# Expert weights split on GpSimd during the attention, and a longer lag of the exponentials

## The chip, the cores and the metric

One Trainium2 chip, all 8 cores, one program per core without exchange between them. Two cores share a batch of 2048 tokens, each owning 1024. The metric is the device time of the slowest core in microseconds.

## The reference, cut to what matters

Four batches of 2048 tokens with 256 features, one transformer layer with two post-norms:

```
x = layernorm(x + attention(x))          # 16 heads of 16
x = layernorm(x + ffn(x))

attention, per head, blocks of 32 tokens:
    low   = mean(Q block) . mean(K block) * 0.25
    chosen = top 512 of the 64 x 64 blocks (the diagonal band always)
    hi    = exp(Q K * 0.25 - row max over the chosen blocks), times V
    rest  = 32 * exp(low - row max) for blocks not chosen, times mean V
    out   = (hi + rest, brought to one maximum) / their sums

ffn:
    p = softmax(x . router + bias); the best two of 16 get weights c
    routed = sum over e < 15 of c[e] * (silu(x gate[e]) * (x up[e])) down[e] + c[15] * x
    shared = (silu(conv3(x)) * (x shared_up)) shared_down
    return routed + shared
```

All 15 experts are computed for every token; their weights c decide what is added.

## The kernel before, in words

The program has three blocks of instructions, one behind the other, with all engines meeting at each border: `prepare` (projections, search for the chosen blocks), `attend` (line 601) and `ffn` (line 1179).

**`attend`.** A head is 32 tiles. For each tile there are two passes. The first (`product`, L1040) makes masked scores of 128 queries by 512 keys, and VectorE takes the maximum of two such tiles at a time (`pair_max`, L917). When a head's maxima are done (`mfull`, L921), GpSimd rounds them (L827 to L831), TensorE spreads them to rows (`shift`, L1068), ScalarE copies that (L869), GpSimd subtracts it from the mask rows (L840), and SP stores the result into the operand `qa` by eight transfers (`store_shift`, L759), the first two of which the first score of the head waits for. The second pass (`score`, L1056) then gives the scores less their maxima with keys on the partitions, ScalarE takes the exponential (L895) and TensorE multiplies by V (L1080). A loop over steps fixes the order on each engine: at a step, tile `step` has its first pass and tile `step - LAG` its second; `LAG = TILES + 12` is 44. The last head's second pass therefore runs alone for 44 tiles. `fold_at` puts the end of a head's sum 8 steps into the next head's second pass, on TensorE (L1096) and VectorE (L927 to L932). Two tokens of the neighbour's half (the halo, for the convolution) are attended by a chain of small steps at fixed places behind the last product (`HALO_MAX` to `HALO_VAR`). GpSimd per head: mask expansion (L817), rounding, shift, a copy of maxima. SP per head: shift store, operands and masks of later heads, and the gate and up weights of one expert (L804, L805) into `gu_w`; in the last eight heads also a tile of x (L808).

**`ffn`.** Two chunks of 512 tokens, 16 items each: 15 experts and the shared network. All products run as three float16 products (high x high, high x low, low x high), so each weight has to be split into a high and a low half. In the first chunk ScalarE writes the high half and the scaled weight (L1345, L1346 for gate and up, L1353, L1354 for down), GpSimd subtracts (L1292, L1297), three and two experts ahead of TensorE. Per item: TensorE makes gate and up (`up`, L1656), ScalarE applies silu (L1373), VectorE multiplies (`h`, L1529), ScalarE rounds (L1361), GpSimd makes the low half (L1310), TensorE multiplies by the down weights two items later (L1693 to L1695), VectorE adds with the token's weight (`add_y`, L1537). At the front of a chunk stand: residual sum (L1430), statistics (L1418, L1423), root (L1318), normalisation (L1412), transposes (L1604 or L1611), router (L1619), softmax and choice of experts (`front_c`, `front_d`, L1475 to L1519). Chunk 1's front is laid between the items 3 to 12 of chunk 0. `x1` holds the normalised tokens, `comb` the weights.

Of the kernel before, what the change touches and what calls it, by code (L numbers as in the profile page):

```python
# [23 lines left out]
P = 128  # L24
# [19 lines left out]
MASK_K = MASK_Q = 2.0 ** 15  # L44
VW = 32
# [40 lines left out]
def prepare(nc, t, scr, keep):  # L86

    with ExitStack() as ctx:
# [13 lines left out]
        search = sb("search", [P, S_ALL])  # L102
# [8 lines left out]
        full_q = sb("full_q", [P, 2, CHUNK])  # L111
# [3 lines left out]
        low = sb("low", [P, SEGW])  # L115
        norm = sb("norm", [P, SEGW])
        work = sb("work", [P, SEGW])
        ge = sb("ge", [P, SEGW])
        tie_rank = sb("tie_rank", [P, SEGW])
# [481 lines left out]
def attend(nc, t, scr, keep, att, gu_w, w_in, xin, x_in):  # L601
# [7 lines left out]
    with ExitStack() as ctx:  # L609
# [12 lines left out]
        LAG = TILES + 12  # L622
# [17 lines left out]
        pt_low = sb("pt_low", [P, CHUNK])  # L640
        os_ = sb("os_", [P, 2, QUARTER])
# [24 lines left out]
        subtracted, wide_stored = sem("subtracted"), sem("wide_stored")  # L666
        mask_in = [sem(f"mask_in{k}") for k in range(2)]
# [19 lines left out]
        HALO_V, HALO_COPY, HALO_FOLD, HALO_HEADS, HALO_TOKEN, HALO_VAR = (ALL + r for r in (20, 22, 24, 25, 28, 29))  # L687
# [45 lines left out]
        with nc.Block() as block:  # L733
            @block.sync
            def _(sp):
# [50 lines left out]
                for h in range(HEADS):  # L786
# [24 lines left out]
            def _(pool):  # L811
# [37 lines left out]

                low_max(0)  # L850
# [3 lines left out]
                for h in range(HEADS):  # L854
# [4 lines left out]
                    if h + 2 < HEADS:  # L859
                        low_max(h + 2)  # L860

            @block.scalar
            def _(act):
# [40 lines left out]
                evacuate(HEADS - 1)  # L904
                act.wait_ge(os_ready, HEADS)

            @block.vector
            def _(dve):
# [77 lines left out]

                def halo_variance():
# [6 lines left out]
                for step in range(STEPS):  # L994
# [17 lines left out]
                    if step == HALO_VAR:  # L1012
                        halo_variance()
                normalise(HEADS - 1)
                dve.wait_ge(s1_free, S1["fold", HEADS - 1] + 1)
                dve.wait_ge(var_ready, 1)

# [161 lines left out]
def ffn(nc, t, att, xh, hmv, hflag, identity, out, gu_w, w_in, xin, x_in):  # L1179
# [5 lines left out]
    with ExitStack() as ctx:  # L1185
# [10 lines left out]
        W_UNIT = 64.0  # L1196
        HRING = 3
        GU_AHEAD, DOWN_AHEAD = 3, 2
        down_w = sb("down_w", [INNER, EXPERTS, D])

        sh_w = sb("sh_w", [P, TAPS + 2, D])
        gu_hi, gu_lo = (sb(n, [P, EXPERTS, 2, D], F16) for n in ("gu_hi", "gu_lo"))
        down_hi, down_lo = (sb(n, [INNER, EXPERTS, D], F16) for n in ("down_hi", "down_lo"))
# [4 lines left out]
        eps = sb("eps", [P, 1])  # L1208
# [48 lines left out]
        def gu_part(w, i, experts):  # L1257
            return w[:, i] if i < EXPERTS else experts[:, 0:TAPS + 1]
# [603 lines left out]
```

## Time and profile before

| what | value |
|---|---|
| runs | 613.65, 615.62, 634.64 us; median 615.62 |
| profiled execution | 612.11 us; span of the slowest core, core 6: 610.3 us |
| spans of the cores | 606.5 to 610.3 us |
| busy, share of the span | PE 89%, DVE 81%, ACT 66%, POOL 27% |
| blocks on core 6 | `attend` until 445.7 us, `ffn` from 446.2 us |
| expert stage, 456 to 472 us | 16 us: PE 11.47 busy, DVE 13.32, ACT 11.10, POOL 6.00 |
| expert stage, 490 to 512 us | 22 us: PE 22.00 busy, DVE 17.02, ACT 18.53, POOL 15.77 |
| TensorE's granted clock | 0.955 of full speed over the span; 0.50 from 446 to 456 us |

PE is TensorE, PEld its weight loads, DVE VectorE, ACT ScalarE, POOL GpSimd, SP the engine that issues most transfers. A matmul is drawn longer than the time until the next one may follow it. An idle time in brackets stands before the instruction, with what ended it.

### The profile page before, as it was taken

To read this page: it belongs to the slowest core of one execution; us is meant where nothing else is said; L and a number is where in the kernel's file an instruction comes from. 1 tells how busy PE (TensorE), PEld (TensorE's weight loads), DVE (VectorE), ACT (ScalarE), POOL (GpSimd) and SP (SyncE) were. 2 spreads that over 40 slices of the span, in tenths; PEclk is the share of its full clock that TensorE was granted. 3 is DMA by queue.
4 is the path that set the end of the run, shared out by engine and by line. 5 is a ranking of instruction groups with operands and counts; after the bars stand their busy time and mean duration, and the time that the engine had idled before them with its cause. 6 is when DMAs were issued, how large, how long until landed. Compare 5 with 4: busy or idle time off the path is not lost. (4 is left out here: it accounts for less than half of the span.)

```text
span 610.3 us, 12206 instructions; the slowest of 8 cores (606.5 to 610.3 us)
## 1 busy us (share of the span) xinstructions
PE 544.2 (89%) x4579; PEld 215.1 (35%) x4579; DVE 493.9 (81%) x836; ACT 400.6 (66%) x779; POOL 165.1 (27%) x224
## 2 busy tenths in 40 slices
PE   1967668999999999999999999999947999899993
PEld 0513431122323323232223222323224566466652
DVE  2588879989999999999899989992158787886555
ACT  1533110289899999999899989998756788242222
POOL 8242430210222012211221021102024677333221
PEclk9998995589999999999999999999969899999998
DMA  8332920037447753766457655741040000001000
GB/s 228 121 105 81 131 45 31 18 49 111 78 71 112 119 84 71 97 118 96 81 92 125 93 93 85 115 75 35 1 174 2 2 1 1 0 2 35 0 1 34
DMA packets 33280, 42.87 MB, mean 70 GB/s; under 512 B 8067, under 2 KB 23685, under 8 KB 33094
## 3 DMA queue, kind: packets, MB, share of 16 engines
q1 hardware_dynamic: 32582, 41.46, 36.6%
q10 hardware_dynamic: 640, 0.64, 0.5%
q8 instruction: 36, 0.59, 0.5%
q14 instruction: 22, 0.18, 0.1%
HBM read 33.02 MB, written 6.56 MB: 65 GB/s over the span
## 5 line engine op out<-in xcount | busy, mean ns | idle before, releaser
L917 DVE TENSOR_REDUCE mx<-s 128x1 f32<-128x1024 f32 x256 | 298.9, 1219 | 11.0 <-PE s L1040 8.7
L895 ACT ACTIVATE pt<-s 128x512 f32<-128x512 f32 x512 | 272.7, 600 | 35.8 <-PE s L1056 33.4
L1040 PE MATMUL s<-ka,qa 64*128 64x512 f16 x512 | 169.3, 407 | 5.5 <-DVE mx L917 2.7
L1080 PE MATMUL acc<-pt,v 128*32 128x256 f32 x2048 | 164.3, 393 | 0.8
L1056 PE MATMUL s<-qa,ka 64*128 64x512 f16 x512 | 160.6, 386 | 3.3 <-issue 2.9
L1080 PEld LDWEIGHTS acc<-pt,v 128*32 128x32 f32 x2048 | 40.9, 108 | 98.9 <-ACT pt L895 59.5
L1056 PEld LDWEIGHTS s<-qa,ka 64*128 64x128 f16 x512 | 36.4, 93 | 108.3 <-ACT pt L895 79.3
L827 POOL TENSOR_TENSOR mb<-mfull,down 128x8 f16<-128x8 f32 x16 | 3.5, 221 | 235.2 <-DVE mfull L921 235.2
L1373 ACT ACTIVATE sg<-gu 128x512 f32<-128x512 f32 x32 | 19.1, 596 | 60.3 <-PE gu L1656 59.0
L1310 POOL TENSOR_TENSOR h_lo<-hh,h_hi 128x512 f16<-128x512 f32 x32 | 37.1, 1161 | 72.4 <-ACT h_hi L1361 72.4
L1529 DVE TENSOR_TENSOR hh<-sg,gu 128x512 f32<-128x512 f32 x32 | 22.0, 686 | 36.7 <-issue 32.1
L1537 DVE SCALAR_TENSOR_TENSOR ysum<-yd,comb,ysum 128x256 f32<-128x256 f32 x120 | 49.7, 477 | 1.4 <-PE yd L1695 1.4
L1656 PE MATMUL gu<-x_hi,gu_hi 128*128 128x512 f16 x116 | 44.4, 383 | 2.5 <-DVE hh L1529 2.5
L1040 PEld LDWEIGHTS s<-ka,qa 64*128 64x128 f16 x512 | 35.3, 94 | 27.0 <-DVE mx L917 21.7
L1656 PE MATMUL gu<-x_lo,gu_hi 128*128 128x512 f16 x116 | 44.4, 383 | 0.0
L1656 PE MATMUL gu<-x_hi,gu_lo 128*128 128x512 f16 x116 | 44.3, 382 | 0.0
L1693 PE MATMUL yd<-down_hi,h_hi 128*128 128x256 f16 x120 | 33.0, 275 | 3.3 <-POOL h_lo L1310 3.3
L1694 PE MATMUL yd<-down_lo,h_hi 128*128 128x256 f16 x120 | 32.9, 274 | 0.0
L1695 PE MATMUL yd<-down_hi,h_lo 128*128 128x256 f16 x120 | 32.9, 274 | 0.0
L472 PE MATMUL ps_qk<-gu_w,wk 128*128 128x512 f32 x32 | 17.9, 671 | 12.9 <-DMA bias_qk<-in_bias_qk 12.9
L840 POOL TENSOR_TENSOR em<-em,sh 128x512 f16<-128x512 f16 x16 | 18.6, 1160 | 29.6 <-ACT sh L869 29.6
L383 DVE TENSOR_SCALAR_CACHE_REDUCE maskb<-norm,st 128x512 f16<-128x512 f32 x33 | 24.6, 746 | 1.2
(269 smaller groups left out, 603.8 us busy)
## 6 DMA issues: line engine op xcount, KB each, us to landing
qa<-s_q SPq DMA_DIRECT2D x96, 128.0 KB, 4.4
ka<-s_k SPq DMA_DIRECT2D x96, 64.0 KB, 4.6
qa<-em SPq DMA_DIRECT2D x134, 16.0 KB, 1.8
s_k<-parts SPq DMA_DIRECT2D x8, 256.0 KB, 2.1
s_wide<-em SPq DMA_DIRECT2D x15, 128.0 KB, 5.1
qa<-s_wide SPq DMA_DIRECT2D x30, 64.0 KB, 4.2
gu_w<-in_gate SPq DMA_DIRECT2D x15, 128.0 KB, 4.0
gu_w<-in_up SPq DMA_DIRECT2D x15, 128.0 KB, 4.6
```

Of the source, the lines that this page charges most:

```text
L383: nc.vector.tensor_scalar(maskb[:], norm[:], v, 0.0, ALU.is_ge, ALU.add, accum_out=CNT).then_inc(counted, 1)
L895: nc.scalar.activation(pt[:, tile % PTS], s2[:, entry % RINGS], ACT.Exp, scale=1.0 / SCORE_UNIT).then_inc(s2_free, 1)
L917: nc.vector.reduce_max(mx[:, h % TINY, tq, half:half + 1], s1[:, entry % 2].rearrange("p a k -> p (a k)"), AX_X).then_inc(s1_free, 1)
L1040: mm = nc.tensor.matmul(s1[:, entry % 2, w % 2], qa[0:ROWS, h % 2, kc, tq * P:(tq + 1) * P], ka[0:ROWS, h % 2, kc * CHUNK:(kc + 1) * CHUNK ...
L1056: nc.tensor.matmul(s2[:, entry % RINGS], ka[ROWS:P, h % 2, k * P:(k + 1) * P], qa[ROWS:P, h % 2, k // 4, c * CHUNK:(c + 1) * CHUNK], start ...
L1080: last = nc.tensor.matmul(acc[i * VW:(i + 1) * VW, h % 2], v[:, h, k], probs, start=(k == 0), stop=(k == KT - 1))
L1310: nc.gpsimd.tensor_tensor(h_lo[:, n % HRING], hh[:, n % ITEMS % 2], h_hi[:, n % HRING], ALU.subtract).then_inc(h_lo_ready, 1)
L1537: last = nc.vector.scalar_tensor_tensor(ysum[:, s, j], yd[:, e % 2, j], weight, ysum[:, s, j], ALU.mult, ALU.add)
L1656: last = nc.tensor.matmul(dst, w, x[:, s, a, c0:c0 + CHUNK], start=(i == 0), stop=(i == len(passes) - 1))
L1693: nc.tensor.matmul(yd[:, e % 2, j], h_hi[:, n % HRING, cols], hi, start=True, stop=False)
L1694: nc.tensor.matmul(yd[:, e % 2, j], h_hi[:, n % HRING, cols], lo, start=False, stop=False)
L1695: last = nc.tensor.matmul(yd[:, e % 2, j], h_lo[:, n % HRING, cols], hi, start=False, stop=True)
```

## The change

`LAG` becomes 46. The last halo steps (`HALO_V` to `HALO_VAR`) move two steps on. The down weights are no longer loaded at the start of `ffn` in one transfer but per expert, behind gate and up, into a buffer that exists from the start and that serves as working space of `prepare` before. GpSimd splits each expert's weights in `attend`, behind the shift of a later head, in place: the two float16 halves take the space of the float32 weight. ScalarE's and GpSimd's splits in `ffn` remain for the shared network alone, at items 4 and 6. VectorE adds the residual for 15 of the 16 heads in `attend`, and `ffn` adds the last. ScalarE's function tables are loaded by a one-column activation right behind the use of another (and the root's once at the end of `attend`). The transposes of the first chunk start per tile. In the first chunk the second half of `front_d` and the start of the running sum move behind item 2's product, and item 0 is added behind item 3's.

```diff
-        LAG = TILES + 12
+        LAG = TILES + 14
-        HALO_V, HALO_COPY, HALO_FOLD, HALO_HEADS, HALO_TOKEN, HALO_VAR = (ALL + r for r in (20, 22, 24, 25, 28, 29))
+        RESIDUAL_AT = ALL + 33
+        HALO_V, HALO_COPY, HALO_FOLD, HALO_HEADS, HALO_TOKEN, HALO_VAR = (ALL + r for r in (22, 24, 26, 27, 30, 31))
...
                     if h >= 1:
-                        sp.dma_start(gu_w[:, h - 1, 0], t["gate"][:, h - 1]).then_inc(w_in, 16)
-                        sp.dma_start(gu_w[:, h - 1, 1], t["up"][:, h - 1]).then_inc(w_in, 16)
+                        if h == 1:
+                            sp.wait_ge(out_stored, 16 * 3)
+                        for dst, src in ((gu_w[:, h - 1, 0], t["gate"]), (gu_w[:, h - 1, 1], t["up"]), (down_w[:, h - 1], t["down"])):
+                            sp.dma_start(dst, src[:, h - 1]).then_inc(w_in[(h - 1) % 2], 16)
...
+                def split(i, w, scaled):
+                    halves = w.bitcast(F16)
+                    hi, lo = halves[..., 0:D], halves[..., D:2 * D]
+                    nc.gpsimd.tensor_scalar(scaled, w, W_UNIT, None, ALU.mult).then_inc(split_done, 1)
+                    pool.wait_ge(split_done, 3 * i + 1)
+                    nc.gpsimd.tensor_copy(hi, scaled).then_inc(split_done, 1)
+                    pool.wait_ge(split_done, 3 * i + 2)
+                    nc.gpsimd.tensor_tensor(lo, scaled, hi, ALU.subtract).then_inc(split_done, 1)
+                    pool.wait_ge(split_done, 3 * i + 3)
+                def split_expert(e):
+                    pool.wait_ge(w_in[e % 2], 16 * 3 * (e // 2 + 1))
+                    split(2 * e, gu_w[:, e], scaled[:])
+                    split(2 * e + 1, down_w[:, e], scaled[:, 0])
...
                     shift(h)
                     if h + 2 < HEADS:
                         low_max(h + 2)
+                    if h >= 2:
+                        split_expert(h - 2)
+                split_expert(EXPERTS - 1)
...
                 evacuate(HEADS - 1)
+                nc.scalar.activation(neg[:], identity[:, 0:1], ACT.Sqrt)
...
+                def residual():
+                    dve.wait_ge(x_in, 16 * (OWN_T // P))
+                    dve.wait_ge(s1_free, S1["fold", HEADS - 2] + 1)
+                    for c in range(QCH):
+                        x = xin[:, c].rearrange("p j (h d) -> p j h d", h=HEADS)[:, :, 0:HEADS - 1]
+                        a = att[:, 0:HEADS - 1, c * 4:(c + 1) * 4].rearrange("p h j d -> p j h d")
+                        nc.vector.tensor_tensor(x, x, a, ALU.add).then_inc(residual_done, 1)
...
+                def preload(function):
+                    nc.scalar.activation(next(spare), eps[:], function)
                 def root(var, ready, done, count, s):
+                    preload(ACT.Sqrt)
                     act.wait_ge(ready, count)
                     nc.scalar.activation(std[:, s], var, ACT.Sqrt, bias=eps[:, 0:1]).then_inc(done, 1)
+                    if count > 1 or s:
+                        preload(ACT.Silu)
...
                 def front_exp(ch):
+                    preload(ACT.Exp)
                     act.wait_ge(logit_ready, ch + 1)
                     nc.scalar.activation(prob[:], prob[:], ACT.Exp).then_inc(exp_done, 1)
+                    preload(ACT.Silu)
...
-                        if ch == 0 and e + GU_AHEAD < ITEMS:
-                            split_gu(e + GU_AHEAD)
-                        if ch == 0 and e + DOWN_AHEAD < ITEMS:
-                            split_down(e + DOWN_AHEAD)
+                        if ch == 0 and e == SHARED_GU_AT:
+                            split_shared(0)
+                        if ch == 0 and e == SHARED_DOWN_AT:
+                            split_shared(1)
...
-                for i in range(GU_AHEAD):
-                    split_gu(i)
                 front_ln(0, 0)
...
                 def front_a(ch, s, base):
-                    dve.wait_ge(x_in, 16 * (OWN_T // P))
-                    a = att[:, :, ch * TJ:(ch + 1) * TJ].rearrange("p h j d -> p j h d")
-                    nc.vector.tensor_tensor(x1[:, s].rearrange("p j (h d) -> p j h d", h=HEADS),
-                                            xin[:, s].rearrange("p j (h d) -> p j h d", h=HEADS), a, ALU.add).then_inc(seq, 1)
+                    x = xin[:, s, :, (HEADS - 1) * HD:]
+                    nc.vector.tensor_tensor(x, x, att[:, HEADS - 1, ch * TJ:(ch + 1) * TJ], ALU.add).then_inc(seq, 1)
...
                             front_c(0, routed)
-                            front_d(0, 0, 0)
                         if ch == 0 and e == 1:
                             halo_columns()
-                        if e == 0:
-                            dve.wait_ge(x1_ready, ch + 1)
+                            rest = front_d(0, 0, 0)
+                            next(rest)
+                        if ch == 0 and e == 2:
+                            next(rest, None)
+                        if e == (0 if ch else 2):
+                            dve.wait_ge(x1_ready, (ch + 1) * TJ)
...
-                        if ch or e >= 2:
+                        if ch == 0 and e == 3:
+                            add_y(0, 0)
+                        if ch or e >= 3:
                             add_y(*divmod(ch * ITEMS + e - 2, ITEMS))
...
                 def first_turn():
-                    pe.wait_ge(x1_ready, 1)
-                    for a in range(HALVES):
-                        for j in range(TJ):
+                    for j in range(TJ):
+                        pe.wait_ge(x1_ready, j + 1)
+                        for a in range(HALVES):
```

## Rows read from the trace of the kernel before

**Rows 1.** Stage table: us, busy us (count) of PE, PEld, DVE, ACT, POOL; clock; DMA

```profile
200.00:300.00 100.00, 98.37 (x1064) 29.71 (x1060) 96.53 (x101) 90.75 (x181) 17.76 (x35) 1.00 0.59 95
...
530.00:596.00 66.00, 66.00 (x404) 39.10 (x402) 41.96 (x98) 20.75 (x36) 18.50 (x16) 1.00 0.03 9
```

**Rows 2.** Chain of waits: start us, us, what; two full-speed items of the first chunk

```profile
489.90 2.60 PE gu L1656 x12
...
493.81 2.59 PE gu L1656 x12
```

**Rows 3.** Timeline (start us, us, engine, line, operation) at the start of the expert stage

```profile
446.42 1.22 DVE L1430 TENSOR_TENSOR x<-xin,att 128x1024 f32<-128x1024 f32 x1 [0.72 <-PEq L733]
...
449.22 0.28 DVE L1423 BATCH_NORM_AGGREGATE mv<-stats 128x2 f32<-128x6 f32 x3
...
449.58 1.28 ACT L1318 ACT_TABLE_LOAD   x1
...
450.87 0.30 ACT L1318 ACTIVATE std<-mv,eps 128x4 f32<-128x4 f32 x1
...
452.86 1.97 PE L1604 MATMUL gu<-identity,x 128*128 128x128 f32 x8 [7.91 <-DVE x L1412]
...
457.61 1.04 PE L1670 MATMUL gu<-x_lo,gu_hi 128*128 128x512 f16 x4 [0.26 <-DVE x_lo L1450]
```

**Rows 4.** Timeline of TensorE in the first chunk; idle before in brackets

```profile
468.00 0.28 PE L1693 MATMUL yd<-down_hi,h_hi 128*128 128x256 f16 x1 [1.82 <-POOL h_lo L1310]
...
471.94 0.39 PE L1656 MATMUL gu<-x_hi,gu_hi 128*128 128x512 f16 x1 [2.45 <-DVE hh L1529]
...
477.53 0.38 PE L1656 MATMUL gu<-x_hi,gu_hi 128*128 128x512 f16 x1
...
488.42 0.28 PE L1693 MATMUL yd<-down_hi,h_hi 128*128 128x256 f16 x1 [0.33 <-POOL h_lo L1310]
...
525.53 0.39 PE L1656 MATMUL gu<-x_hi,sh_hi 128*128 128x512 f16 x1 [1.82 <-DVE hh L1529]
```

**Rows 5.** Groups by line: shapes, count | busy us, mean ns | idle before

```profile
L1537 DVE SCALAR_TENSOR_TENSOR ysum<-yd,ysum 128x256 f32<-128x256 f32 x8 | 2.8, 416 | 0.0
...
L1292 POOL TENSOR_TENSOR gu_lo<-gu_w,gu_hi 128x512 f16<-128x512 f32 x15 | 17.3, 1159 | 1.6 <-ACT gu_w L1346 1.6
...
L1297 POOL TENSOR_TENSOR down_lo<-down_w,down_hi 128x256 f16<-128x256 f32 x15 | 11.1, 743 | 11.2 <-ACT down_w L1354 11.2
...
L817 POOL COPY em<-mt 128x512 f16<-128x512 f16 x15 | 9.2, 611 | 0.0
```

**Rows 6.** Timeline of VectorE and GpSimd in the first chunk

```profile
461.91 0.23 DVE L1498 TENSOR_TENSOR prob<-prob,col 128x64 f32<-128x64 f32 x1
...
517.71 2.13 POOL L1292 TENSOR_TENSOR sh_lo<-sh_w,sh_hi 128x1024 f16<-128x1024 f32 x1 [0.73 <-ACT sh_w L1346]
...
518.10 1.82 DVE L1498 TENSOR_TENSOR prob<-prob,col 128x64 f32<-128x64 f32 x1
```

**Rows 7.** Timeline of VectorE and GpSimd in the attention

```profile
233.90 9.24 DVE L917 TENSOR_REDUCE mx<-s 128x1 f32<-128x1024 f32 x8 [0.23 <-PE s L1040]
...
234.01 1.16 POOL L840 TENSOR_TENSOR em<-em,sh 128x512 f16<-128x512 f16 x1 [1.90 <-ACT sh L869]
...
298.93 4.79 DVE L917 TENSOR_REDUCE mx<-s 128x1 f32<-128x1024 f32 x4 [1.09 <-PE s L1040]
...
359.73 4.79 DVE L917 TENSOR_REDUCE mx<-s 128x1 f32<-128x1024 f32 x4 [1.31 <-PE s L1040]
```

**Rows 8.** Tile qa, 292 to 300 us: its transfers, from issue to landing

```profile
DMA to landing us min/median/max: 1.8/1.8/3.1
```

**Rows 9.** Timeline behind the last product of the attention

```profile
419.21 0.59 PE L1056 MATMUL s<-qa,ka 64*128 64x512 f16 x2 [0.28 <-issue]
...
437.58 5.50 ACT L895 ACTIVATE pt<-s 128x512 f32<-128x512 f32 x10 [0.45 <-PE s L1056]
```

**Rows 10.** DMA issues: KB each, median us to landing

```profile
gu_w<-in_up SPq DMA_DIRECT2D x15, 128.0 KB, 4.6
```

More of the change, by code:

```diff
@@ L114, in prepare @@
         halo_bd = sb("halo_bd", [P, HALVES, HALO, HEADS])
-        low = sb("low", [P, SEGW])
+        low = over_weights(SEGW)
         norm = sb("norm", [P, SEGW])
-        work = sb("work", [P, SEGW])
-        ge = sb("ge", [P, SEGW])
-        tie_rank = sb("tie_rank", [P, SEGW])
+        work = over_weights(SEGW)
+        ge = over_weights(SEGW)
+        tie_rank = over_weights(SEGW)
         maskb = sb("maskb", [P, SEGW], F16)
@@ L1013, in _ @@
                         halo_variance()
+                    if step == RESIDUAL_AT:
+                        residual()
                 normalise(HEADS - 1)
@@ L1207, in ffn @@
         hstd = sb("hstd", [HALO, 2])
-        eps = sb("eps", [P, 1])
+        eps, idle = sb("eps", [P, 1]), sb("idle", [P, 12])
+        spare = (idle[:, i:i + 1] for i in range(12))
         x1 = sb("x1", [P, 2, TJ, D])
@@ L1255, in ffn @@
         FINISH = 2
-        def gu_part(w, i, experts):
-            return w[:, i] if i < EXPERTS else experts[:, 0:TAPS + 1]
-        def down_part(w, i, experts):
-            return w[:, i] if i < EXPERTS else experts[:, TAPS + 1]
+        SHARED_PARTS = (slice(0, TAPS + 1), slice(TAPS + 1, TAPS + 2))
         with nc.Block() as block:
@@ L1375, in chunk @@
                             front_exp(0)
-                            for i in range(DOWN_AHEAD):
-                                split_down(i)
                         if ch or e:
@@ L1391, in chunk @@
                             front_exp(ch + 1)
-                for i in range(GU_AHEAD):
-                    split_gu(i)
                 front_ln(0, 0)
                 nc.scalar.activation(hstd[:, 0:1], hmv[:, 1:2], ACT.Sqrt, bias=eps[0:HALO, 0:1]).then_inc(halo_std, 1)
+                preload(ACT.Silu)
                 first_turn()
@@ L1413, in normalise @@
                                                        ALU.subtract, ALU.mult)
+                        if tile_ready is not None:
+                            last.then_inc(tile_ready, 1)
                     return last
@@ L1582, in chunk @@
                             if e == 12:
-                                front_d(ch + 1, 1 - s, base)
+                                for part in front_d(ch + 1, 1 - s, base):
+                                    pass
                 front_a(0, 0, 0)
@@ L1762, in build @@
         gu_w = sb("gu_w", [P, EXPERTS, 2, D])
+        down_w = sb("down_w", [INNER, EXPERTS, D])
         xin = sb("xin", [P, QCH, CHUNK // P, D])
-        w_in, x_in = (ctx.enter_context(nc.semaphore(n)) for n in ("ffn_w_in", "ffn_x_in"))
+        w_in = [ctx.enter_context(nc.semaphore(f"ffn_w_in{k}")) for k in range(2)]
+        x_in = ctx.enter_context(nc.semaphore("ffn_x_in"))
         with ExitStack() as inner:
```

97 lines of the change are left out of this document (46 added, 51 removed).

## The prediction

> **What bounds the kernel now.** I read the stage table first: it cuts the span of 610.3 us into stages, and the reader is to see which engine is full in each. In the attention VectorE and TensorE are both full, 96.53 and 98.37 of 100 us, and in the second chunk of the expert stage TensorE has no idle time at all, 66.00 of 66 [rows 1]. There an item takes 3.91 us, from one block of twelve gate and up products to the next, with twelve down products between [rows 2]. So what is left lies in two places: between the end of the attention and the first full-speed item, and at the few points where a full engine waits.
>
> For the first place I read the timeline at the block border. ScalarE first splits three experts' weights, and only then, at 449.58, loads the table for the root; the root runs at 450.87, though VectorE, which began its sum of 1.22 us at 446.42, had the variances by 449.50. The transposes start at 452.86 and the last third of item 0's products at 457.61 [rows 3]. Next I read TensorE alone for idle brackets in the first chunk: 1.82, 2.45, 0.33 and 1.82 us. The second is followed by a stretch at the lower clock: 5.59 us from 471.94 to 477.53 where 3.91 would do [rows 4, 2]. Each bracket is 0.16 short, since a product is drawn 0.38 long at a pitch of 0.22. Sum of the chunk's lost time: 6.42 + 4 x 0.16 + 1.68 = 8.7 us.
>
> For the second place I read VectorE through the attention. A head's rhythm breaks twice on this core, by 1.09 and 1.31 us [rows 7]; there a score waits for the shift that GpSimd computes and SP stores, and one of its eight stores takes 3.1 us to land instead of 1.8 [rows 8].
>
> **The change, part by part.**
>
> *Start of the expert stage.* ScalarE's three splits leave, the table for the root is loaded in the attention behind the last evacuation (while VectorE still normalises the last head), and VectorE adds one head, 64 columns, instead of 1024: 0.23 us as another 64-column sum [rows 6] for 1.22. So the variances are there at 449.50 - 1.0 = 448.5 and the root runs at once, 2.3 us earlier. From the root to the first transpose it is 1.99 us, for a reciprocal and four tiles [rows 3]; now one tile is enough, which saves three tiles' share, about 1.0. The eight transposes take 1.97 us, longer than the tiles come, so they set the pace and all behind them moves as they do. Taken: -3.3 us; ends -2.3 (no overlap) and -4.3 (another us, if the higher clock is there from the start).
>
> *First chunk.* ScalarE loses two large and two small copies per item, GpSimd two subtractions (1.16 and 0.74 us [rows 5]). The down product of item 0 waited 1.82 us for a low half that GpSimd and ScalarE made late; with the tables loaded right after use, and only the activation and the rounding in front, that goes. The 2.45 us were VectorE's routing arithmetic, done in one piece; now it is cut in two around the activations. The third, 1.82 us before the shared item, is the routing of chunk 1, and it is long because GpSimd holds VectorE: a 64-column product takes 0.23 us alone and 1.82 at 518.10, where it ends 0.08 us after the GpSimd subtraction that began at 517.71 for 2.13 [rows 6]. Without the weight subtractions beside it I price that routing 1.6 us shorter, which is what this one instruction lost; that leaves 0.2 of idle.
>
> The Trainium skill, "SBUF — State Buffer", section "Who interferes with whom", says that a VectorE instruction with two SBUF inputs and a GpSimd instruction that reads SBUF exclude each other for their whole length. The trace agrees here, 1.82 against 0.23 us. If the two shared the port at half rate instead, the instruction would lose 0.23, not 1.6, and the sum would be 1.4 us smaller.
>
> What is late next: I walked the new order with the rows' durations. The running sum is first formed, and item 0 first added, after VectorE's third and fourth products instead of at once. An addition is four times 0.42 us at its pitch [rows 5]; so the slot that item 2's down products need is free some 1.6 us after TensorE has run out of work (item 4's products are done). Then item 4 has the shared weights' split (about 2 us on ScalarE, an estimate from GpSimd's 2.13 for the same columns [rows 6]), the root of chunk 1 and two table loads of 1.28 [rows 3] in one row: item 5's activation is 1.5 us late and TensorE loses 0.2 us; but if GpSimd's 2.13 us subtraction starts ahead of VectorE's sum for chunk 1, which falls at nearly the same moment, it loses 2.3. I take 1.2 us. New idle: 1.6 + 1.2 + 0.2 = 3.0, bounds 1 and 6. First chunk: -8.7 + 3.0 = -5.7 us. Second chunk: full before, unchanged; the early table loads add one tiny activation each, beside a ScalarE that has slack there. Expert stage: -3.3 - 5.7 = -9.0.
>
> *GpSimd's splits in the attention.* Per expert there are six instructions: scale, round and subtract for 512 columns and for 256. No row shows the scaling; a one-input copy of 512 is 0.61, a two-input subtraction 1.16 and 0.74 [rows 5]. Bounds: 0.61 + 0.61 + 1.16 + 0.35 + 0.35 + 0.74 = 3.8 and, all at two-input price, 5.7 us; nearer 4, as two of three are one-input. GpSimd is busy 17.76 of 100 us, in which five heads pass [rows 1]; 20 to 28 more fit. The split begins behind the head's shift and is over long before the next. What it delays is the next mask expansion, on which SP waits ahead of its mask store and weight loads; SP gets there later anyway, behind its operand loads. VectorE's pair maxima beside GpSimd's work are not slower: eight in 9.24 us with a GpSimd subtraction of 1.16 under them, that is 1.16 each [rows 7], so none was held. Cost: 0. What hides it is GpSimd's own idle time; without that each head would pay up to the 4 us.
>
> *Transfers.* One 1.9 MB load becomes 15 of 128 KB, each on SP behind gate and up of the same expert; one such load lands in 4.6 us [rows 10]. New waits: GpSimd's for the expert's three loads (behind it queue the next expansion and rounding; the loads are issued a good half head before), SP's once for stores that ended before the attention, VectorE's for the fold of the second last head (behind it only the last one). A head issues three instead of two, and operand loads start a unit later. The queue has to be empty when the shift's stores come; I expect it to be, by about 1 us, and the new lag gives the stores another 1.1. Cost 0; upper bound in the rivals.
>
> *Lag 46 instead of 44.* The pair maxima set the pace until the last product, so the lag costs only behind it: two more tiles at ScalarE's 5.50 us for ten, +1.10 us [rows 9]. Scores get one unit (1.1 us) more for the shift: of 1.09 and 1.31 some 2.2 goes, and the 0.28 that the last head's scores wait at 419.21 [rows 7, 9]. The halo's last steps stay on the same step as the fold that they followed, so they cost nothing new. The residual for 15 heads (about 2.6 us on VectorE) falls where VectorE waits for the last folds. Attention: +1.1 - 2.2 - 0.3 = -1.4; ends +1.1 (the breaks stay) and -1.4.
>
> **Sum:** -9.0 - 1.4 = -10.4 us: the span goes from 610.3 to 599.9, the profiled execution from 612.11 to 601.7. That execution lies 3.5 us under the median of the runs, 615.62; from the median the same sum gives 605.2. I name 603.5, between the two.
>
> **Rivals.**
>
> *No new idle, all gains.* The order in the first chunk leaves TensorE waiting 1 us or less and the front gains its upper end: -13 to -14 us, 598 to 602. For it: ScalarE and GpSimd have much less to do per item. Against it: item 0's addition does stand behind two more products on VectorE. 27%.
>
> *The idle moves.* VectorE's work of the first chunk is not less, only spread; if item 4's row of splits, roots and loads is late twice, or a pause brings the lower clock as at 471.94, new idle is 6 us: -7, about 607. 20%.
>
> *The shift's stores come late in every head (slower).* Place: SP's queue, a head's store behind 128 KB more. Price: what a store lands beyond 1.8 us plus the unit gained, in 14 heads. It decides where a head loses 0.75 us, that is stores that land after about 3.7 us, while the worst seen is 3.1 [rows 8]. At 4.5 us each the loss is 14 x 1.6 = 22, some 12 us slower, 628. 4%.
>
> *GpSimd holds the pair maxima.* The added 15 x 4 = 60 us on VectorE's path: +50, 665. By the equal pitch of rows 7 it doesn't happen. The Trainium skill, "Perfetto Trace Analysis", section "Optimizing Scalar/DVE Operations", warns that moving work between these two engines may not help as they share a port. By that rule alone the attention would pay. 2%.
>
> *The splits don't leave the critical path* (the front is held by something else, such as the border between the blocks): -3, about 611. 5%.
>
> **How the numbers follow.** Forecast 42%, no new idle 27, idle moves 20, held front 5, slower 6. Two per cent, 12.3 us, is about what a measurement of this kernel can tell from no change. Faster by more: the second case and a fifth of the forecast, 0.35. Slower by more: 0.05. Within: 0.60. The range must reach the second and third cases with the offset between execution and median: 597 to 611; the forecast's own range is 600 to 607.
>
> **What would show it.** Root of the first chunk near 2.3 us behind the block's first VectorE instruction; first product of item 1 some 3.3 us earlier; no bracket before item 0's down products, one of about 1.6 before item 2's, none over 0.5 before the shared item; chunk 1's 64-column products near 0.23 us. In the attention: no break over 0.3 us in any head, pair maxima at 1.16 us, GpSimd busy some 4 us more per head, one more unit behind the last product. I would be wrong if breaks came back in several heads, or if TensorE's idle in the first chunk stayed above 6 us.

## The result and the profile after

The changed kernel takes 605.15 us in the median of four runs (604.78 to 606.92); the kernel before took 613.65 and 615.62. In some executions of either kernel the cores of one die, or of both, ran some per cent longer at a lower granted clock; ratios leave these out, and where an experiment has no others, its stage times are those of cores 4 to 7. The ratio is 0.9851, with a 95% interval of 0.9808 to 0.9895. So the kernel is 1.5% faster: this lies within the band of 2% that I called the likeliest, but the interval excludes 1. The profiled execution took 605.47 us, with a span of 603.7 on core 7; before it was 610.3 on core 6.

Where the 6.6 us between the two spans came from, stage by stage, by the starts of the same instructions (first pair maximum, last product of the attention, first VectorE instruction of the expert stage, first product of item 1 and of the second chunk):

| stage | before, core 6 | after, core 7 | difference | forecast |
|---|---|---|---|---|
| start of the program to first pair maximum | 92.40 | 95.20 | +2.80 | 0 |
| to the last product of the attention | 317.68 | 314.76 | -2.92 | -2.2 to -2.4 |
| to the expert stage | 36.34 | 37.36 | +1.02 | +0.8 |
| to item 1's first product | 13.77 | 11.33 | -2.44 | -3.3 |
| to the second chunk's first product | 71.85 | 66.73 | -5.12 | -5.7 |
| to the end | 78.26 | 78.32 | +0.06 | 0 |

The forecast of the third stage is the 1.10 of the lag less the wait of 0.28 at 419.21, which lies behind the last product (410.08).

The first rows of after are its timeline at the start of the expert stage, which answers to rows 3 (start us, us, engine, line, operation; idle before it in brackets):

```profile
445.14 1.28 ACT L939 ACT_TABLE_LOAD   x1
...
447.32 0.23 DVE L1459 TENSOR_TENSOR xin<-xin,att 128x64 f32<-128x64 f32 x1 [0.72 <-PEq L744]
...
449.44 0.30 ACT L1355 ACTIVATE std<-mv,eps 128x4 f32<-128x4 f32 x1 [2.01 <-DVE mv L1453]
...
450.45 1.97 PE L1639 MATMUL gu<-identity,x 128*128 128x128 f32 x8 [4.61 <-DVE x L1440]
...
456.08 1.03 PE L1706 MATMUL gu<-x_lo,gu_w 128*128 128x512 f16 x4
...
458.65 0.38 PE L1692 MATMUL gu<-x_hi,gu_w 128*128 128x512 f16 x1
```

The table is loaded in the attention's last microseconds, the sum costs 0.23 us, and the root follows the variances at once. The transposes start 3.13 us behind the sum; before, it was 6.44 [rows 3]. But from there to item 1 it takes 8.20 us instead of 7.33. The stage table of both kernels shows why (us, busy us and count of PE, PEld, DVE, ACT, POOL; granted clock; DMA share, GB/s). After:

```profile
448.00:450.00 2.00, 0.00 (x0) 0.00 (x0) 1.55 (x11) 0.54 (x3) 0.00 (x0) 0.74 0.46 47
450.00:452.00 2.00, 1.55 (x8) 1.51 (x8) 1.37 (x4) 1.43 (x2) 0.00 (x0) 0.50 0.84 287
...
454.00:456.00 2.00, 2.00 (x6) 0.71 (x5) 1.61 (x4) 0.00 (x0) 0.00 (x0) 0.55 0.00 0
456.00:458.00 2.00, 2.00 (x17) 1.53 (x14) 0.23 (x1) 0.84 (x2) 0.00 (x0) 1.00 0.03 8
```

And before, where the transposes began at 452.86:

```profile
454.00:456.00 2.00, 2.00 (x8) 0.86 (x6) 1.14 (x2) 1.01 (x2) 0.00 (x0) 0.50 0.72 256
456.00:458.00 2.00, 1.74 (x8) 0.60 (x7) 1.85 (x5) 1.47 (x2) 0.00 (x0) 0.94 0.23 80
```

By these rows the higher of the two levels (1.2 and 2.4 GHz) comes back at 455.8 us in the one and at 456.2 in the other. Counted from the first VectorE instruction of the stage that is 8.5 us after the change and 9.8 before it (8.2 to 9.2 and 9.3 to 11.6 over the eight cores): 1.3 us earlier, where the transposes came 3.3 earlier. So the earlier work ran longer at the lower level.

In the first chunk three idle brackets of TensorE are left, in place of the four of rows 4:

```profile
474.09 0.27 PE L1729 MATMUL yd<-down_w,h_hi 128*128 128x256 f16 x1 [1.65 <-DVE ysum L1566]
480.25 0.39 PE L1692 MATMUL gu<-x_hi,gu_w 128*128 128x512 f16 x1 [0.79 <-DVE hh L1558]
483.76 0.28 PE L1729 MATMUL yd<-down_w,h_hi 128*128 128x256 f16 x1 [0.74 <-POOL h_lo L1342]
```

The first stands ahead of item 2's down products, as forecast (1.6). The other two belong to item 5. Their origin is a pair of rows that answers to rows 6, GpSimd's subtraction for the shared item and VectorE's 64-column sum for the second chunk:

```profile
475.56 2.13 POOL L1334 TENSOR_TENSOR sh_lo<-sh_w,sh_hi 128x1024 f16<-128x1024 f32 x1 [0.73 <-ACT sh_w L1383]
...
475.67 2.09 DVE L1459 TENSOR_TENSOR xin<-xin,att 128x64 f32<-128x64 f32 x1
```

The sum began 0.11 us behind the subtraction and ended 0.07 behind it: 2.09 us for work of 0.23. This is the case that the prediction put at a toss-up, and it fell the same way on all eight cores, each with these brackets. The Trainium skill, "SBUF — State Buffer", section "Who interferes with whom", says that the port pair which the two engines share is an exclusive lock, and that the order of issue decides who blocks; the trace agrees, with 2.09 against 0.23 us for the one that came second. What hangs on the sum is the root for the second chunk, and behind the root on ScalarE item 5's activation:

```profile
479.66 0.30 ACT L1355 ACTIVATE std<-mv,eps 128x4 f32<-128x4 f32 x1 [2.66 <-DVE mv L1453]
```

ScalarE had its table loaded and was idle for 2.66 us, longer than the 1.86 that the sum lost.

In the attention, one expert's split on GpSimd, and the pair maxima that run above it:

```profile
258.54 1.49 POOL L867 TENSOR_SCALAR scaled<-gu_w 128x512 f32<-128x512 f32 x1
260.09 0.61 POOL L869 CAST gu_w<-scaled 128x512 f16<-128x512 f32 x1
260.79 1.17 POOL L871 TENSOR_TENSOR gu_w<-scaled,gu_w 128x512 f16<-128x512 f32 x1
262.05 0.85 POOL L867 TENSOR_SCALAR scaled<-down_w 128x256 f32<-128x256 f32 x1
262.96 0.40 POOL L869 CAST down_w<-scaled 128x256 f16<-128x256 f32 x1
263.45 0.67 POOL L871 TENSOR_TENSOR down_w<-scaled,down_w 128x256 f16<-128x256 f32 x1
```

```profile
255.93 10.31 DVE L952 TENSOR_REDUCE mx<-s 128x1 f32<-128x1024 f32 x9 [0.40 <-PE s L1087]
```

The six instructions take 5.2 us, and nine maxima in 10.31 us are 1.15 each, as without them [rows 7]. Behind the first scores the only wait over 0.45 us between pair maxima is one of 0.78 at 124 to 127 us (on core 3 a second of 0.76, at 126), in the second head. The kernel before has that one too, on seven cores with a second of 0.76, and then the two breaks on all eight. The stores of the shift land no earlier: in this window (292 to 300 us, which holds six of a head's eight stores) tile qa's transfers take

```profile
DMA to landing us min/median/max: 1.8/2.2/3.2
```

against 1.8/1.8/3.1 [rows 8]; all eight, up to 302 us, take 1.8/1.8/3.2. The longest of the whole attention takes 4.1 us on this core, where it was 3.3 on core 6 before. They are late as before or later, and no score waits.

The six stages hold 10.4 us of forecast and 6.6 of measurement, and 2.8 of the gap of 3.8 lie where I looked at nothing: before the first pair maximum. TensorE's first rows, before (core 6) and after (core 7):

```profile
12.87 3.48 PE L472 MATMUL ps_qk<-gu_w,wk 128*128 128x512 f32 x4 [12.87 <-DMA bias_qk<-in_bias_qk]
16.32 1.10 PE L504 MATMUL ps_m<-xsum,wq 128*128 128x64 f32 x8
17.26 1.06 PE L504 MATMUL ps_m<-xsum,wk 128*128 128x64 f32 x8
18.16 3.65 PE L472 MATMUL ps_qk<-gu_w,wk 128*128 128x512 f32 x8
```

```profile
13.01 3.78 PE L480 MATMUL ps_qk<-gu_w,wk 128*128 128x512 f32 x4 [13.01 <-DMA bias_qk<-in_bias_qk]
16.59 1.81 PE L512 MATMUL ps_m<-xsum,wq 128*128 128x64 f32 x8
18.19 1.92 PE L512 MATMUL ps_m<-xsum,wk 128*128 128x64 f32 x8
19.89 4.85 PE L480 MATMUL ps_qk<-gu_w,wk 128*128 128x512 f32 x8
```

The first products start 0.14 us apart; those behind them cost up to twice as much for longer. VectorE's reduction over blocks, which opens the search, starts at 23.80 us here and at 26.73 there; of these 2.93 us all but the 0.14 is in the length of the products. Over the cores it starts at 22.15 to 24.78 us before and at 23.65 to 26.73 after. The change does touch this stage: it lays its scratch over the weights. Chance or change, that was the first question.

### The profile page after: what moved, and what is told of

Its sections match the earlier page's. It is cut to its first block and busy times, and to the rows that moved or that the text cites. A ratio compares the mean times of both kernels' runs of the same rounds, so it can differ in the third digit from the quotient of the medians.

```text
span 603.7 us, 12226 instructions; the slowest of 8 cores (601.2 to 603.7 us)
## 1 busy us (share of the span) xinstructions
PE 545.8 (90%) x4579; PEld 216.1 (36%) x4579; DVE 487.2 (81%) x838; ACT 381.4 (63%) x733; POOL 215.7 (36%) x284
## 5 line engine op out<-in xcount | busy, mean ns | idle before, releaser
L1692 PE MATMUL gu<-x_hi,gu_w 128*128 128x512 f16 x232 | 73.6, 378 | 0.8 <-DVE hh L1558 0.8
L1692 PE MATMUL gu<-x_lo,gu_w 128*128 128x512 f16 x116 | 43.9, 379 | 0.0
L1729 PE MATMUL yd<-down_w,h_hi 128*128 128x256 f16 x120 | 32.7, 273 | 3.5 <-POOL h_lo L1342 1.9
L1731 PE MATMUL yd<-down_w,h_lo 128*128 128x256 f16 x120 | 32.7, 273 | 0.0
L1730 PE MATMUL yd<-down_w,h_hi 128*128 128x256 f16 x120 | 32.7, 273 | 0.0
L1692 PEld LDWEIGHTS gu<-x_hi,gu_w 128*128 128x128 f16 x232 | 22.6, 98 | 25.6 <-DVE hh L1558 1.1
L480 PE MATMUL ps_qk<-gu_w,wk 128*128 128x512 f32 x32 | 19.4, 721 | 13.0 <-DMA bias_qk<-in_bias_qk 13.0
```

Of the source, the lines that this page charges most:

```text
L1692: last = nc.tensor.matmul(dst, w, x[:, s, a, c0:c0 + CHUNK], start=(i == 0), stop=(i == len(passes) - 1))
L1729: nc.tensor.matmul(yd[:, e % 2, j], h_hi[:, n % HRING, cols], hi, start=True, stop=False)
L1730: nc.tensor.matmul(yd[:, e % 2, j], h_hi[:, n % HRING, cols], lo, start=False, stop=False)
L1731: last = nc.tensor.matmul(yd[:, e % 2, j], h_lo[:, n % HRING, cols], hi, start=False, stop=True)
```

## The experiments

**The lag alone.** The kernel before with:

```
-        LAG = TILES + 12
+        LAG = TILES + 14
...
-        HALO_V, ..., HALO_VAR = (ALL + r for r in (20, 22, 24, 25, 28, 29))
+        HALO_V, ..., HALO_VAR = (ALL + r for r in (22, 24, 26, 27, 30, 31))
```

> The kernel before with one part of the change: exponentials 46 tiles behind the maxima, and the halo's last steps one unit later. Theory of the prediction (the two breaks of a head's rhythm are scores that come before the shift's last store; one unit more is enough): from the first pair maximum to the last product of the attention 314 to 315.3 us on every core instead of 316 to 318.1, no break over 0.45 us from the second head on; from there to the first VectorE instruction of the expert stage 37.1 to 37.4 instead of 36.0 to 36.4; expert stage as before, 162.2 to 164. Net -1.5 to -2 us. Rival (the breaks went because GpSimd's or the queue's new work moved them): breaks of 0.7 to 1.4 us stay in two heads, net +1. Start of the program, up to the reduction of the maxima over blocks: theory that its 2.9 us in the changed kernel are chance in the loads' landing: here anything from 22 to 27 us. Theory that they come with the scratch laid over the weights: 22 to 25 us on all cores, as before.

Measured: 612.5 us, ratio to the kernel before 0.9979 (0.9954 to 1.0005). First maximum to last product 314.5 to 315.2 us on every core, from there to the expert stage 37.4 to 37.6, expert stage 162.5 to 164.9. Behind the second head one core shows one break of 0.66 us, the others none. The interval of the ratio includes 1, so the time by itself does not show the gain; the stages do. So the breaks went with the unit of lag, and GpSimd's splits, absent here, cost the attention nothing: with them it is 314.2 to 314.9. The start ran from 22.4 to 27.3 us, with the old scratch; its latest core:

```profile
27.25 0.69 DVE L371 TENSOR_REDUCE rm<-ps_m 128x8 f32<-128x512 f32 x1 [3.37 <-PE ps_m L516]
```

**The lag taken back.** The changed kernel with the two lines as they were, and the residual two steps earlier.

> The changed kernel with the lag put back to 44 tiles and the halo's last steps (and the residual) one unit earlier; weights still split by GpSimd in the attention. If the lag alone took the breaks away: breaks of 0.7 to 1.5 us are back in two or three heads, first maximum to last product 316 to 318 us instead of 314.2 to 314.9; behind it 36.3 instead of 37.4; expert stage 156.3 to 156.8. Net +0.5 to +2 us against the changed kernel. If the splits and the down loads behind the shift make the stores later than they were: more breaks than two, over 319 us. If the lag does nothing here: 314.5 and net -1. The start of the program: 23.7 to 26.7 on all cores if the scratch over the weights is what made it later; 22 to 27 with no relation if it is chance.

Measured: 608.14 us, 0.9899 (0.9857 to 0.9942); that is 3.0 over the changed kernel, more than the 0.5 to 2 that I expected. First maximum to last product 317.1 to 318.2 us, behind it 36.0 to 36.6, and on every core the same two heads break again; here core 2:

```profile
301.05 2.35 DVE L952 TENSOR_REDUCE mx<-s 128x1 f32<-128x1024 f32 x2 [1.27 <-PE s L1087]
...
361.48 2.36 DVE L952 TENSOR_REDUCE mx<-s 128x1 f32<-128x1024 f32 x2 [0.91 <-PE s L1087]
```

They are as many and as long as before the change (0.86 to 1.62 and 0.71 to 1.18 us over the cores, where it was 0.87 to 1.45 and 0.70 to 1.31), so neither the splits nor the down loads behind the shift made the stores later by anything that counts. The start: 22.2 to 25.9 us.

**Scratch of its own.**

```
         def over_weights(width):
             taken[0] += width
-            return early[:, taken[0] - width:taken[0]]
+            return sb(f"own{taken[0]}", [P, width])
```

> The changed kernel with the first stage's scratch (the search table, the queries, the work tiles of the selection) in memory of its own instead of over the experts' down weights; nothing else differs. If laying it over the weights made the start 2.9 us longer: the reduction of the maxima over blocks begins at 22.2 to 24.8 us, as in the kernel before, with 4.48 us between the spread means and it on every core, and the time falls by 2 to 3 us to about 602.5. If it is chance in the loads and the clock: the start varies by core as in the changed kernel, 23.7 to 26.7, and the time is 604 to 607.

Measured: 605.86 us, 0.9867 (0.9815 to 0.992). The start runs from 22.1 to 27.7 us within one execution, cores 0 and 5:

```profile
22.10 0.69 DVE L379 TENSOR_REDUCE rm<-ps_m 128x8 f32<-128x512 f32 x1 [2.31 <-PE ps_m L524]
```

```profile
27.74 0.69 DVE L379 TENSOR_REDUCE rm<-ps_m 128x8 f32<-128x512 f32 x1 [4.41 <-PE ps_m L524]
```

Nothing was gained. With the first experiment this settles it: the scratch is not the cause, and a start anywhere from 22 to 28 us belongs to the execution. The profile of before, 22.15 to 24.78 on its eight cores, was a good draw.

**The shared split one item earlier.** `SHARED_GU_AT, SHARED_DOWN_AT = 4, 6` becomes `3, 6`.

> The changed kernel with the shared weights' first split made one item earlier on ScalarE and GpSimd, so that GpSimd's subtraction of 2.13 us no longer runs when VectorE adds the last head's 64 columns for chunk 1. If that subtraction holds the sum (2.09 us where 0.23 is its price) and with it the root, item 5's activation and its down products: the sum takes 0.2 to 0.3 us, the two idle brackets of 0.79 and 0.74 us of TensorE go, first product of the second chunk 1.5 to 1.9 us nearer to the start of the expert stage, which lasts 154.6 to 155.2 us instead of 156.4. The bracket of 1.65 us ahead of item 2's down products stays. Rival (ScalarE's row of split, table loads and root is what is late, not the sum): brackets stay within 0.3 us, expert stage 156.2 to 156.7.

Measured: 603.47 us, 0.9837 (0.9782 to 0.9893); expert stage 154.5 to 155.1 us on all cores. On core 6 the subtraction and the sum no longer meet:

```profile
467.81 2.13 POOL L1334 TENSOR_TENSOR sh_lo<-sh_w,sh_hi 128x1024 f16<-128x1024 f32 x1 [0.68 <-ACT sh_w L1383]
```

```profile
471.83 0.23 DVE L1459 TENSOR_TENSOR xin<-xin,att 128x64 f32<-128x64 f32 x1
```

Both brackets of item 5 are gone, and of TensorE's idle only the one ahead of item 2's down products is left (1.66 at 470.25). From item 1 to the second chunk it takes 64.88 us instead of 66.74: the 1.86 for which one instruction of 0.23 us had been held (1.6 of the whole stage, by the medians of the cores). The edit takes ScalarE's split out of item 4's row as well. That this was not what helped follows from the trace of the changed kernel alone, where ScalarE waited 2.66 us for the sum's result; no run moves the one without the other.

**Item 0's addition first, the weighted tokens later.** In VectorE's chunk, shortened:

```
-  if e == (0 if ch else 2):      # ysum = x1 * comb + x1
+  if e == (0 if ch else 6):      # ysum = x1 * comb + (x1 if ch else ysum)
...
-  ysum = yd * weight + ysum
+  ysum = yd * weight + (ysum if n else x1)
```

For this run and the next three, stage times of cores 4 to 7 stand in place of a ratio.

> The changed kernel with VectorE's order of the first chunk altered: item 0's down products are added to the normalised tokens directly, and the weighted tokens, which had to be formed before it (2.57 us), are added four items later. If VectorE's order is what holds the slot that item 2's down products need (bracket of 1.65 us): that bracket goes, VectorE's sum for chunk 1 comes 2.5 us earlier and no longer meets GpSimd's 2.13 us subtraction, so the brackets of 0.79 and 0.74 go as well; expert stage 152.6 to 153.4 us instead of 156.4. If only the first goes: 154.6 to 155. Rival (the addition moves the wait to another place, since VectorE's work is not less): 155.5 to 157.

Measured: expert stage 153.8 to 154.1 us, 2.5 less than in the changed kernel; between the two values I had named. The bracket of 1.65 is gone and so is that of 0.79; that of 0.74 stayed (core 6):

```profile
476.96 0.28 PE L1731 MATMUL yd<-down_w,h_hi 128*128 128x256 f16 x1 [0.75 <-POOL h_lo L1342]
```

```profile
471.47 1.28 ACT L1350 ACT_TABLE_LOAD   x1
...
472.88 0.28 ACT L1355 ACTIVATE std<-mv,eps 128x4 f32<-128x4 f32 x1
473.18 1.28 ACT L1350 ACT_TABLE_LOAD   x1
...
474.58 0.58 ACT L1404 ACTIVATE sg<-gu 128x512 f32<-128x512 f32 x1
```

The sum takes 0.22 us here and the root waits for nothing. But TensorE comes to item 5 earlier by the bracket that is gone, and now ScalarE is late: its row of a split of 2 us, two table loads and the root is still one piece, and item 5's activation stands behind it. The last run tests this.

**TensorE busy at the border.** 26 products of 256 columns ahead of the transposes, into an accumulator that item 0 overwrites:

```
+  for i in range(26):
+      nc.tensor.matmul(gu[:, 0, 0, 0:D], gu_hi[:, 0, 0, 0:P], gu_hi[:, 0, 1], start=True, stop=True)
   first_turn()
```

> The changed kernel with 26 products of 256 columns into an accumulator that is overwritten later, on TensorE at the border between attention and expert stage, where it is idle for 4.6 us. My forecast had all of the front 3.3 us earlier; the transposes came 3.3 earlier, item 1's products only 2.45, and I put the missing 0.85 down to the clock, which rose no earlier relative to its work. If so: granted clock 1.00 from the transposes on, eight products of item 0 at a pitch of 0.22 instead of 0.43 us, expert stage 1 to 2.2 us shorter, 154.2 to 155.4. Rival (the front is set by the copies on VectorE and ScalarE between the transposes and the products, whatever the clock): under 0.5 us. If the extra products delay the transposes: +0.5 to +1.

Measured: expert stage 154.9 to 155.0 us on cores 4, 5 and 7, 1.5 less. Core 5, and the first row of core 6:

```profile
445.55 3.00 PE L1754 MATMUL gu<-gu_w 128*128 128x256 f16 x26 [1.45 <-PEq L744]
448.71 1.41 PE L1639 MATMUL gu<-identity,x 128*128 128x128 f32 x8 [0.16 <-DVE x L1440]
450.79 0.38 PE L1701 MATMUL gu<-x_hi,gu_w 128*128 128x512 f16 x1 [0.67 <-ACT x_hi L1365]
451.01 0.38 PE L1702 MATMUL gu<-x_hi,gu_w 128*128 128x512 f16 x1
```

```profile
445.94 4.41 PE L1754 MATMUL gu<-gu_w 128*128 128x256 f16 x26 [1.45 <-PEq L744]
```

Item 0's products follow each other at 0.22 us instead of 0.43. On core 6 the clock had already fallen when the extra products began; they took 4.41 us, the transposes started 1.1 us late, and half of the gain remained (155.7). So the clock was worth 1.5 us of the front, more than the 0.86 that my forecast of it missed by, because the transposes too had been at the lower level in both kernels.

**TensorE busy at the start.** 36 products of zeros, 512 columns each, while the first loads are under way.

> The changed kernel with 36 products of zeros on TensorE at the start, while it waits for the first loads. On the cores where the start is long, the products that follow the loads run at twice the price for 5 to 6 us more (four products in 3.8 us, eight small ones in 1.8 instead of 1.1). If the lower clock makes the two kinds of start: reduction of the maxima 4.48 us behind the spread means on all eight cores, and it begins at 21 to 23.8 us; slowest core 2 to 3 us shorter, median about 602.5. If the loads alone make them (they land late on those cores): starts up to 26 us stay, time 604 to 607.

Measured: reduction over blocks at 22.1 to 22.6 us on cores 4 to 7, each 4.48 us behind the spread means; of the other four cores one has 5.91. The mechanism is read from a later run that carries the same edit, the last one below.

**The three edits together.**

> The three edits together in the changed kernel: item 0's addition without the weighted tokens ahead of it, TensorE busy at the border, TensorE busy at the start. By the sums of the single ones: expert stage about 151 to 152 us, start as in the run with the zeros, in all 5 to 7 us under the changed kernel: 598 to 600 us, and faster than the kernel before by 2.3 to 2.6 per cent. If the gains overlap (border and order both move the same wait): 601 to 602.

Measured: expert stage 152.2 to 152.5 us, that is 2.5 and 1.5 less than 156.4: the gains add, though I had expected 151 to 152. Start 20.6 to 22.8 us on all eight cores. Spans of cores 4 to 7 593.6 to 595.9, where the changed kernel had 601.4 to 603.7 on them; the better start is part of this.

**The changed kernel once more**, for its start and as neighbour of the last run.

> The changed kernel once more, unaltered, beside the next one on the same chip. If its late start in the first profile (23.7 to 26.7 us up to the reduction of the maxima) was chance: another spread, between 22 and 28 us, with both 4.48 and 5.4 to 5.8 us between spread means and reduction. From there on the stages repeat: 68.4 to 69.2 us to the first pair maximum, 314.1 to 315 to the last product, 37.4, expert stage 156.2 to 157 with brackets of 1.65, 0.79 and 0.74 us. Time 603 to 607 us.

Measured: 605.35 us, 0.9885 (0.9809 to 0.9961). Start 22.2 to 26.9 us; one core of the later kind (5.81 us between means and reduction), five in the first profile. Expert stage 156.2 to 157.1.

**The three edits, and the shared splits at items 7 and 11** (`SHARED_GU_AT, SHARED_DOWN_AT = 7, 11`).

> The three edits of the earlier run together, and the shared weights' two splits made at items 7 and 11 instead of 4 and 6. The bracket of 0.74 us ahead of item 5's down products stayed when the order of VectorE was altered. If ScalarE's row at item 4 (split of 2.1 us, two table loads of 1.28, the root) makes it: no idle bracket over 0.2 us is left in the first chunk behind item 1, expert stage 151.3 to 151.8 us on an undisturbed die instead of 152.3 to 152.5; the whole 597 to 600 us, 2.2 to 2.7 per cent under the kernel before. If something else makes it: a bracket of about 0.7 stays, 152.3. If the later splits meet the routing of chunk 1: a new bracket ahead of the shared item.

Measured: 600.48 us, ratio to the kernel before 0.9796 (0.9754 to 0.9838), and 0.9 per cent under the changed kernel beside it (599.0 to 601.0 us against 604.1 to 607.7), at the upper end of what I expected. Expert stage 151.2 to 151.7 us on seven cores, 152.2 on the one whose border products came at the lower clock; no idle bracket is left in the first chunk behind item 0, no new one ahead of the shared item. So it was ScalarE's row. The kernel beats both others. But its slowest core spans 599.2 us and the seven others 592.8 to 596.8. On that core the start took 27.2 us to the reduction, in spite of the zeros:

```profile
12.61 1.98 PE L483 MATMUL ps_qk<-gu_w,wk 128*128 128x512 f32 x4 [0.67 <-DMA bias_qk<-in_bias_qk]
16.36 1.26 PE L518 MATMUL ps_m<-xsum,wq 128*128 128x64 f32 x8 [1.77 <-DVE xsum L352]
17.41 1.92 PE L518 MATMUL ps_m<-xsum,wk 128*128 128x64 f32 x8
19.12 6.07 PE L483 MATMUL ps_qk<-gu_w,wk 128*128 128x512 f32 x8
```

```profile
18.00:20.00 2.00, 2.00 (x8) 1.57 (x8) 0.00 (x0) 0.63 (x4) 0.00 (x0) 0.50 0.67 211
```

The first four products came at the full rate (1.98), then TensorE waited 1.77 us for sums of a load that landed late, and the granted clock shows 0.50 behind that. So the later kind of start is a clock that is low when the loads are in: the zeros remove it on most cores, and where it stayed, TensorE had waited for one more load. This reading rests on three cores: this one, one more of this run (1.11 us of idle, eight products in 5.35) and the one of 5.91 above (1.39 us, 5.12). A further core of this run kept its clock through 1.18 us of idle (3.65), so what decides between the two kinds stays open.

## Why the prediction was right or wrong

The attention came out by the mechanism that was forecast. Two steps failed. In the front, "all behind them moves as they do" did not hold: the transposes moved 3.31 us, item 1 moved 2.44, since the clock did not move with the work. And two per cent as "about what a measurement of this kernel can tell from no change", on which the 60% rest, was wrong: a change of 1.5% showed, with an interval of 0.9808 to 0.9895. Besides, one term was mis-sized: the 1.2 us for item 5 measured 1.85.

*Attention.* Right in mechanism. The lag alone removes the breaks, and its removal brings them back. Up to the last product the term was -2.92 where I had at most -2.4; the two breaks make 2.40 of it, and a third wait of 0.76 us at 125 us, which I had not counted, is gone on this core as well (with the lag alone it stays on two cores and is shorter on two). Behind the last product it was +1.02, where one unit less the wait of 0.28, which is gone too, gives +0.8. GpSimd's splits cost nothing, also as forecast. Their price was mis-sized: 5.2 us per expert, near the upper bound of 5.7, where I took a value near 4. The scaling of 512 columns, which no row had shown, is 1.49 us; a one-input copy of 0.61 was the wrong neighbour. Their cover was wide enough.

*Front.* The step that the transposes "set the pace and all behind them moves as they do" failed. The transposes moved 3.31 us, as summed; item 1 moved 2.44. I moved the work and left the clock at its place relative to the work, while its return moved only 1.3 us. The border experiment gave 1.5 us from the clock alone. The run with the lag taken back shows the same within one execution: the transposes start 3.13 us behind the first VectorE instruction on all cores, the higher level comes back 7.0 to 7.3 us behind it on four cores and 9.4 to 9.8 on the other four, and item 1 starts at 10.6 to 10.7 on the former and at 11.8 to 12.0 on the latter.

*First chunk.* New idle 1.65 + 0.79 + 0.74, and 0.16 for each bracket: 3.66 us where I took 3.0. The first bracket (1.6) and the last point (no idle ahead of the shared item, chunk 1's 64-column products at 0.19 to 0.23 us) came as walked. The step that missed is the 1.2 for item 5: taken between 0.2 and 2.3 as a toss-up, it was 1.85 with its brackets' 0.16s, on all cores, because the two engines' rows lead to that meeting every time. With the collision removed both brackets went, and ScalarE had waited for the sum, so the price is that of the held sum.

*Base of the sum.* The 8.7 us of lost time in the first chunk of before hold 1.68 of lower clock behind the pause of 2.45 us. In that execution only cores 2 and 6 paid: their expert stages took 163.9 us, the other six 162.2 to 162.7. After, all are at 156.3 to 156.7. So the stage gained 7.5 us on the profiled core and about 6 on the others; I summed for the core that had drawn the worst. No run takes the parts of the change in this stage apart (splits gone from it, tables loaded early, one head in place of sixteen, the new order); what each gave is read from the traces alone.

*Start.* Not in the sum at all. "Durations of the stages before stay" was never said, only assumed, and the two profiles differ there by 2.8 us against the change. The runs show it as chance: 22 to 28 us with either scratch. Without it, the spans differ by 9.4 us, against 10.4 in the sum; and over all these runs the median of fourteen executions of before (611.7 to 617.6), 613.8, lies 8.7 over that of after and its repetition (605.2).

*The stated time.* From the median, the sum gave 605.2, and I named 603.5, halfway to the value from the profiled execution. 605.15 came. The close agreement owes much to chance: front and chunk were summed too large, the attention too small, and neither base was the kernel's middle: 612.11 and 615.62, where the fourteen executions give 613.8.

*The 2%.* "About what a measurement of this kernel can tell from no change" was too coarse a step. Runs of the kernel before differ by 1%, and the ratio was known to 0.45%: 1.5% was told from nothing. With 60% on a change within those two per cent and a forecast of -1.4 to -2.0%, text and chances did not fit each other. The rivals: no new idle fell with the 3.66 us; idle that moves was half right (3.66 us new, not 6); shift stores that come late in every head, maxima held by GpSimd and a held front were shown wrong by the breaks, the 1.15 us and the root's place.

## What to carry to other kernels

Pull work ahead of TensorE's idle time and ask when its clock comes back: here it came back 1.3 us earlier where the work came 3.3 earlier, and a few products into a buffer that is overwritten later were worth 1.5 us. Where two engines' rows bring a two-input VectorE instruction and a long GpSimd one together, it is no toss-up: here they met on all eight cores, and with one of them an item earlier the 1.86 us were won. And before a sum is made on the slowest core of one profile, compare the stages over all cores: what only some of them show (a late start, a stretch at the lower clock) is that execution's, and in a single profile it can hide a change of 1%.

## What the runs showed that I had not expected

The eight cores of one execution come to the same instruction of their start almost 6 us apart (22.1 and 27.7 us), and the time is that of the last. The Trainium skill, "TensorE: Matmul & The Clock Gate", section "Part 1: The HAM clock gate", says that the number of slow products at a kernel's start varies from run to run; the starts here agree: it takes 4.5 to 4.7 or 5.4 to 6.9 us between the same two instructions, and of the changed kernel's eight cores five were of the later kind in one execution and one in the other. Why single loads land later on some cores stays open.

The granted clock reads 1.00 in after's first 26 us, though four products took 3.78 us there and 1.98 with TensorE kept busy: ahead of the first recorded change the column doesn't show the level, and the products' own durations have to be read. GpSimd multiplies 512 columns by a constant in 1.49 us, 2.4 times its cast of the same columns (0.61).
